# Sharing out the rests of 59 tiles, and moving softmax operations, in the scores stage

## The edit

VectorE makes the rests (and adds the bias) of 53 tiles instead of 44, GpSimd those of 6 instead of 15. The gathers signal in two groups, the first 60 edge tiles and the last 19. A generator on VectorE does the softmax operations that need no late gather, one step in each of the tiles from 48 on: the comparisons of keys, the masks made from them, and the sum and the leaky ReLU of the first 60 edge tiles. Behind the tiles VectorE does the same for the last 19 edge tiles alone. TensorE takes its first softmax step behind product 53, its first late one, where it took it behind product 45, its second. `Halves`, `add_halves`, `turn_blocks` and `pause` are unchanged helpers.

```diff
--- before.py
+++ after.py
@@ -2065,13 +2065,13 @@
         part = [st.sb(f"part{n}", [P, NET, 2 * HEADS]) for n in range(2)]
         raw = st.sb("raw", [P, NET, HEADS])
         scores = st.sb("scores", [P, GROUPS * GT, HEADS])
-        gathered = st.slots(st.dma_sem, "gathered", 2)
+        gathered = [st.slots(st.dma_sem, f"gathered{part_of}_", 2) for part_of in ("early", "late")]
         p_w = st.ps("p_w")
         for w, _ in turned_weights:
             w.use(st, p_w)
 
         tiles = [t for t in range(NT) if t % 4]
-        BY_DVE = 44
+        BY_DVE, EARLY = 53, 60
         xt, out = st.slots(st.sb, "xt", 4, [P, D]), st.slots(st.sb, "out", 4, [P, D])
         xf, xf_made = st.slots(st.sb, "xf", 2, [P, KC, P]), st.sem("xf_made")
         xT = Halves(st, "xT", [P, KC, P])
@@ -2185,7 +2185,7 @@
                         if m >= BY_DVE:
                             nc.tensor.matmul(p_out[m % 2][:, :], pick[:, :], bias_rows[:, :], start=True, stop=False)
                         add_halves(nc, p_out[m % 2][:, :], xT, m % 2, w_halves, m < BY_DVE).then_inc(product, 1)
-                        if m > BY_DVE:
+                        if m >= BY_DVE:
                             next(softmax, None)
                 for _ in softmax:
                     pass
@@ -2220,7 +2220,7 @@
                     for n, lst in enumerate(("src_list", "dst_list")):
                         nc.gpsimd.indirect_dma_start(out=part[n][:, t, :], in_=uv[:, :], out_offset=None,
                                                      in_offset=bass.IndirectOffsetOnAxis(ap=c[lst][:, t:t + 1], axis=0))\
-                            .then_inc(gathered[n], 16)
+                            .then_inc(gathered[t >= EARLY][n], 16)
                 pool.wait_ge(xT.made, BY_DVE)
                 for n in range(BY_DVE, len(tiles)):
                     pool.wait_ge(xf_made, n - BY_DVE + 1)
@@ -2258,7 +2258,29 @@
                     ins = V.tensor_copy(of_tile(key, j), p_s[j])
                 ins.then_inc(keys_read, 1)
 
+                def without_scores():
+
+                    V.memset(same_p[:, 0:1], 0.0)
+                    V.memset(same_n[:, GE - 1:GE], 0.0)
+                    dve.wait_ge(keys_read, 1)
+                    V.tensor_tensor(same_p[:, 1:GE], key[:, 1:GE], key[:, 0:GE - 1], ALU.is_equal)
+                    then(V.tensor_tensor(same_n[:, 0:GE - 1], key[:, 1:GE], key[:, 0:GE - 1], ALU.is_equal))
+                    yield
+                    V.tensor_scalar(with_p[:, :], same_p[:, :], -1.0, BIG, ALU.add, ALU.mult)
+                    then(V.tensor_scalar(with_n[:, :], same_n[:, :], -1.0, BIG, ALU.add, ALU.mult))
+                    yield
+                    for n in range(2):
+                        dve.wait_ge(gathered[0][n], 16 * EARLY)
+                    then(V.tensor_tensor(raw[:, 0:EARLY, :], part[0][:, 0:EARLY, 0:HEADS],
+                                         part[1][:, 0:EARLY, HEADS:], ALU.add))
+                    yield
+                    then(V.scalar_tensor_tensor(scores[:, 0:EARLY, :], raw[:, 0:EARLY, :], 0.2, raw[:, 0:EARLY, :],
+                                                ALU.mult, ALU.max))
+
+                preparing = without_scores()
                 for n in range(BY_DVE + 1):
+                    if n >= BY_DVE - 5:
+                        next(preparing, None)
                     if n < BY_DVE:
                         dve.wait_ge(xT.hi_made, n + 1)
                         wait(dve, product, n - 1)
@@ -2271,18 +2293,14 @@
                         V.tensor_tensor(out[m % 4][:, :], p_out[m % 2][:, :], bias[:, :], ALU.add).then_inc(out_made, 1)
 
                 for n in range(2):
-                    dve.wait_ge(gathered[n], 16 * NET)
-                then(V.tensor_tensor(raw[:, :, :], part[0][:, :, 0:HEADS], part[1][:, :, HEADS:], ALU.add))
-                then(V.scalar_tensor_tensor(scores[:, 0:NET, :], raw[:, :, :], 0.2, raw[:, :, :], ALU.mult, ALU.max))
+                    dve.wait_ge(gathered[1][n], 16 * (NET - EARLY))
+                then(V.tensor_tensor(raw[:, EARLY:, :], part[0][:, EARLY:, 0:HEADS], part[1][:, EARLY:, HEADS:], ALU.add))
+                then(V.scalar_tensor_tensor(scores[:, EARLY:NET, :], raw[:, EARLY:, :], 0.2, raw[:, EARLY:, :],
+                                            ALU.mult, ALU.max))
                 for j in range(GT):
                     ins = V.tensor_copy(key_in[:, j, :].rearrange("p (g h) -> p g h", h=HEADS), scores[:, j::GT, :])
                 ins.then_inc(ready, 1)
 
-                V.memset(same_p[:, 0:1], 0.0)
-                V.memset(same_n[:, GE - 1:GE], 0.0)
-                dve.wait_ge(keys_read, 1)
-                V.tensor_tensor(same_p[:, 1:GE], key[:, 1:GE], key[:, 0:GE - 1], ALU.is_equal)
-                then(V.tensor_tensor(same_n[:, 0:GE - 1], key[:, 1:GE], key[:, 0:GE - 1], ALU.is_equal))
                 dve.wait_ge(turned, 1)
                 for j in range(GT):
                     ins = V.tensor_copy(of_tile(sT, j), p_s[j])
@@ -2326,8 +2344,6 @@
                     then(V.tensor_copy(nears[:, :], p_col))
 
 
-                V.tensor_scalar(with_p[:, :], same_p[:, :], -1.0, BIG, ALU.add, ALU.mult)
-                then(V.tensor_scalar(with_n[:, :], same_n[:, :], -1.0, BIG, ALU.add, ALU.mult))
                 V.tensor_tensor_scan(fwd[:, :], with_p[:, :], sT[:, :], -BIG, ALU.add, ALU.max)
                 then(V.tensor_tensor_scan(bwd[:, ::-1], with_n[:, ::-1], sT[:, ::-1], -BIG, ALU.add, ALU.max))
                 ends_of_groups(True)
```

## The program it belongs to

```python
def _L2_gnn_ref(x, edge_index, Ws, Wb, a_w, a_b):
    v_src, v_tgt = (edge_index[0], edge_index[1])
    ...
    for h in range(Ws.shape[0]):
        Wx = x @ Ws[h] + Wb[h]
        d = Wx.shape[-1]
        s = Wx[v_tgt] @ a_w[h, :d] + Wx[v_src] @ a_w[h, d:] + a_b[h]
        s = jax.nn.leaky_relu(s, negative_slope=0.2)
        alpha = _segment_softmax(s, v_tgt, n)
        outs.append(jax.ops.segment_sum(alpha[:, None] * Wx[v_src], v_tgt, num_segments=n))
```

## Where the time went without the edit

| | |
|---|---|
| time, median of 3 runs | 3837.05 us (3835.3 to 3838.2) |
| profiled execution: time, span | 3832.15 us, 3830.5 us |
| granted TensorE clock, mean | 0.934 |
| share of the span busy: TensorE, VectorE, ScalarE, GpSimd | 87%, 69%, 37%, 52% |

### Its profile

The page is one execution under the profiler, slowest core; times in us unless marked ns, Lnnn a source line. Parts: engine busy times, 40 slices in busy tenths (PEclk is TensorE's granted clock), DMA queues, the critical chain, the costliest instruction groups (busy, mean ns, idle before and its releaser), DMA issues. The chain is left out here.

```text
span 3830.5 us, 61755 instructions
## 1 busy us (share of the span) xinstructions
PE 3324.5 (87%) x15228; PEld 2487.9 (65%) x15228; DVE 2630.1 (69%) x5868; ACT 1406.4 (37%) x3144; POOL 2002.1 (52%) x2301
## 2 busy tenths in 40 slices
PE   6999999939999799999777999588796669975999
PEld 4888888826666577777523887577684137741777
DVE  5333333339999599999823998799343768853899
ACT  0111111108999566666533111355212112221222
POOL 1111111156666399999754776334574657754332
PEclk9999999969999899999888999677798989998999
DMA  3333333355555344444297666577452979978898
GB/s 115 119 116 116 116 116 116 116 159 151 162 161 163 119 139 144 143 142 142 90 286 255 210 217 195 188 256 251 124 169 82 315 268 305 309 278 308 273 295 266
DMA packets 400003, 717.77 MB, mean 187 GB/s; under 512 B 101226, under 2 KB 103833, under 8 KB 399770
## 3 DMA queue, kind: packets, MB, share of 16 engines
q1 hardware_dynamic: 333610, 524.76, 41.4%
q0 software_dynamic: 66288, 191.78, 16.5%
HBM read 421.49 MB, written 294.76 MB: 187 GB/s over the span
## 5 line engine op out<-in xcount | busy, mean ns | idle before, releaser
L445 DVE TENSOR_TENSOR sort_res<-sort_p_out,sort_bias 128x512 f32<-128x512 f32 x158 | 109.3, 692 | 390.2 <-PE sort_p_out L242 390.2
L242 PE MATMUL sort_p_out<-sort_w_lo,sort_xT_hi 128*128 128x512 f32 x948 | 371.1, 391 | 0.0
L242 PE MATMUL sort_p_out<-sort_w_hi,sort_xT_hi 128*128 128x512 f32 x948 | 370.6, 391 | 0.0
L548 POOL CAST sort_pos_i<-sort_rank 125x1 int32 (+1 forms) x80 | 17.0, 212 | 570.4 <-DVE sort_rank L434 513.6
L242 PE MATMUL sort_p_out<-sort_w_hi,sort_xT_lo 128*128 128x512 f32 x948 | 271.7, 408 | 0.0
L242 PEld LDWEIGHTS sort_p_out<-sort_w_lo,sort_xT_hi 128*128 128x128 f32 x948 | 178.2, 188 | 40.3
L242 PEld LDWEIGHTS sort_p_out<-sort_w_hi,sort_xT_hi 128*128 128x128 f32 x948 | 178.1, 188 | 39.8
L1903 POOL TENSOR_TENSOR heads_xt<-heads_xt,heads_shift_row 128x512 f32<-128x512 f32 x79 | 106.3, 1348 | 185.8 <-DMA heads_xt<-x 158.4
L520 ACT COPY sort_res<-sort_p_out 128x512 f32<-128x512 f32 x79 | 46.4, 587 | 415.1 <-PE sort_p_out L242 415.1
L242 PEld LDWEIGHTS sort_p_out<-sort_w_hi,sort_xT_lo 128*128 128x128 f32 x948 | 166.6, 189 | 26.4
L927 DVE COPY sums_res<-sums_p_sum 128x512 f32<-128x512 f32 x158 | 107.7, 690 | 90.4 <-DMA sums<-sums_res 61.7
(11 more groups left out here) (469 smaller groups left out, 10672.9 us busy)
## 6 DMA issues: line engine op xcount, KB each, us to landing
sums<-sums_res SPq DMA_DIRECT2D x237, 256.0 KB, 4.4
from_src<-sort_res SPq DMA_DIRECT2D x79, 256.0 KB, 2.0
from_dst<-sort_res SPq DMA_DIRECT2D x79, 256.0 KB, 2.6
from_x<-sort_res SPq DMA_DIRECT2D x79, 256.0 KB, 2.0
sums<-messages_res SPq DMA_DIRECT2D x79, 256.0 KB, 2.0
update_fx<-from_x SPq DMA_DIRECT2D x79, 256.0 KB, 2.6
x<-update_res SPq DMA_DIRECT2D x79, 256.0 KB, 3.8
conv_xt<-x SPq DMA_DIRECT2D x79, 256.0 KB, 3.0
```

The lines of the kernel that those rows point to most:

```text
L242: ins = nc.tensor.matmul(out, x_half[:, i, :], w_half[:, j, :], start=n == 0, stop=n == len(products) - 1)
L445: nc.vector.tensor_tensor(res[n][s % 2][:, :], p_out[n][:, :], bias[n][:, :], ALU.add)\
```

## Forecast, written ahead of the run

The softmax chain was taken to set the stage's end: 58.9 us less 12 of waits and 2.5 of operations is 44.4, ending near 2949.5 instead of 2973.5, 24 us gained; 3813 us forecast, range 3805 to 3822.

## Timing with the edit

The edit saved 0.65% of the run time.

The changed kernel takes 3809.74 us (median, 3807.43 to 3814.56) against 3836.18 us (3833.26 to 3838.2) for the kernel before: 26.4 us less, a ratio of 0.9935 with a 95% interval of 0.9922 to 0.9947.

The account below looks back on a forecast made before the run.

Parts of the forecast that it names:

- That nine tiles at 3.25 us fit into the gap: TensorE's 28.3 us wait before the late products: nine more tiles on VectorE take 29 us and just fill it.
- That the six late products are then through some 39 us earlier: TensorE's stage end: six tiles left at about 2904, not fifteen, at 4.4 us each, through near 2930.
- That the operations put between the tiles fit into VectorE's waits: VectorE's tiles: inserted softmax operations, some 1.7 us a tile in four tiles, should fit into its waits.
- That the softmax chain on VectorE, which starts with the last gathers, then sets the end: End of the stage: the chain, no longer the late products and their stores, ends it, near 2949.5.
- That the chain shrinks from 58.9 to 44.4 us: Softmax chain on VectorE: 12 us saved in waits for TensorE and about 2.5 in moved operations.
- the three waits for TensorE that were priced: VectorE's chain: waits of 8.0, 5.5 and, ahead of the last copies, 5.6 us, 19.1 in all; 7 left.
- That the waits for both early groups of transposes shorten: VectorE's chain: waits of 8.0 and 5.5 us for the first two groups shorten while products still interleave.
- That the later transposes find TensorE free: End of the chain: the later transposes meet no products on TensorE; the wait ahead of the last copies was 5.6 us.
- That the chain starts when it did: Start of VectorE's softmax chain: with the last gathers, at 2904.75 before, so 44.4 us end near 2949.5.

## Review

### Why the prediction held in its range and where its sum was off

The main cause is the gap that the nine tiles fill. Before, TensorE waited 28.3 us for GpSimd, which was still issuing gathers and made its rests (the low halves of the tiles) only then. Fifteen products, the late ones, were left behind that wait; they and their stores ended the stage. With 53 tiles on VectorE instead of 44, and no other edit, the stage, from its first gather to the next stage's first memset, fell from 271.9 to 247.7 us and the time to 3812.9 us. With every other part of the change but 44 tiles, the stage was 270.4 us and the time 3831.7 us, against 3833.35 before. The whole change has a stage of 245.0 us.

- **That nine tiles at 3.25 us fit into the gap:** right. VectorE's pace stayed at 3.25 us a tile over 53 tiles, and the first late product followed without a wait.
- **That the six late products are then through some 39 us earlier:** right. The last one was copied out 228.3 us into the stage instead of 268.7.
- **That the operations put between the tiles fit into VectorE's waits:** right, but three were priced too high. The prediction had 1.7 us in each of four tiles; they took about 1.55, 0.9, 0.65 and 0.65 us.
- **That the softmax chain on VectorE, which starts with the last gathers, then sets the end:** right. The next stage opened 0.92 us behind the chain instead of 10.0 us. With all 59 tiles on VectorE the products were through sooner, yet the stage was 258.2 us, because the chain began 18 us later.
- **That the chain shrinks from 58.9 to 44.4 us:** mis-sized; it measured 40.2. The change took out 18.7 us, not 14.5, in three parts. VectorE's idle time in the chain, waits for ScalarE included, fell from 22.4 to 9.3 us, that is 13.1; the three waits for TensorE that were priced fell from 19.1 to 5.8, where 7 was forecast. Operations moved or shortened took out 3.5 us (two masks 0.95, two comparisons 1.55, a shorter sum and leaky ReLU 1.0), where 2.5 was forecast because the comparisons were taken as hidden in a wait. And a term was missing: six operations of VectorE in the chain were lengthened by GpSimd's rests before and four after, each by about 1 us, which gives 2.1. This part came with GpSimd's fewer rests, six instead of fifteen, and was not forecast.
- **That the waits for both early groups of transposes shorten:** half right. The wait for the turned scores fell from 5.5 to 0.9 us. Of the two waits for the rows, the first grew from 1.8 to 2.7 us: in both kernels the transposes stand behind a product that was running, and VectorE came to them earlier in it, 1.2 us into the product instead of 2.1. The second fell from 6.2 to 0.7, since the products were through.
- **That the later transposes find TensorE free:** right, but they ran slower. The last five took 1.33 us, against 0.71 us before. The granted clock was 1.00 from 2904 to 2932 us, with products running, 0.81 from 2932 to 2938, with TensorE busy for 0.6 of the 6 us, and 0.50 behind that, the lower level of 1.2 GHz. In the kernel before, with products beside the chain, it was 1.00 (2932 to 2964 us). The wait for them still fell, from 5.6 to 1.4 us.
- **That the chain starts when it did:** off by 0.8 us. It began 203.9 us into the stage instead of 203.1.

The sum for the stage is then 18.7 - 0.8 + 9.1 (the gap between the chain's end and the next stage, 10.0 to 0.9) = 27.0 us, where 24 was forecast, with the chain's end taken for the stage's. The 4.2 us by which the chain shrank beyond the forecast were partly offset by its later start and by the 0.9 us left behind it. The 3 us that the stage was off are within the scatter of the times (3807.4 to 3814.6 us for the changed kernel), so that 3809.7 came where 3813 was forecast says nothing of the sum's parts; the stages do.

Of the change's smaller parts, TensorE's step one product earlier takes 1.7 us off the stage (246.0 with it and 53 tiles, 247.7 without), and the operations moved on VectorE another 1.0. These come from one profile each; the times, 3812.9 us for the share alone, 3816.5 with the step and 3809.7 for the whole change, do not order them.

### What to carry to other kernels

Where an engine issues a long list of gathers and has other work queued behind it, read when the list ends, and give just so much of that work to another engine as fills the time until then: 53 tiles here, while 59 cost 12 us against it because they delayed the next chain. Work that is taken off a chain counts where that chain ends the stage: with 44 tiles, the moved operations and TensorE's earlier step made the chain 6.7 us shorter and the stage only 1.5, in one profile, and the time showed no difference that can be told, since the products ended the stage. Where operations of GpSimd run beside a chain on VectorE, price the chain with some lengthened operations.

### What the runs showed of the hardware

Scans and elementwise operations of VectorE on SBUF take about 1 us more when they start under a rest of GpSimd. In the changed kernel's timeline:

```profile
2912.82 2.10 POOL L2228 TENSOR_TENSOR scores_xT_lo<-scores_xf,scores_xT_hi 128x512 fp32r<-128x512 f32 x1 [3.49 <-ACT scores_xf L2205]
...
2913.76 2.52 DVE L2348 TENSOR_TENSOR_SCAN scores_bwd<-scores_with_n,scores_sT 128x640 f32<-128x640 f32 x1
...
2920.99 1.41 POOL L2228 TENSOR_TENSOR scores_xT_lo<-scores_xf,scores_xT_hi 128x512 fp32r<-128x512 f32 x1 [3.02 <-ACT scores_xf L2205]
...
2921.28 1.40 DVE L2331 TENSOR_TENSOR_SCAN scores_row<-scores_link,scores_row 1x128 f32<-1x128 f32 x1
...
2925.95 1.50 POOL L2228 TENSOR_TENSOR scores_xT_lo<-scores_xf,scores_xT_hi 128x512 fp32r<-128x512 f32 x1 [3.55 <-ACT scores_xf L2205]
...
2926.32 1.47 DVE L2355 TENSOR_SCALAR scores_tmp<-scores_with_p 128x640 f32<-128x640 f32 x1
```

Each of the three operations of VectorE starts while a rest runs and ends 0.3 to 1.4 us behind the rest's end. With all tiles on VectorE, and so no rest on GpSimd, the same three take 1.47, 0.41 and 0.49 us. That run has no products beside the chain either, but in the changed kernel an operation between two rests kept its length while products still ran: the next scan of the row, at 2922.60, took 0.39 us. The scan over one partition of 128 elements pays as much as those over 128 partitions. Copies of one column are not held: in the kernel before, four that started from 2920.31 to 2920.50, under a rest that ran from 2919.76 to 2921.36, took 0.14 to 0.15 us, as elsewhere. With fifteen rests six operations of the chain were lengthened in the kernel before, and seven with the moved operations and 44 tiles; with six rests it was four in each of the three kernels with 53 tiles; without rests it was none. It goes the other way too: the rest at 2912.82 began under a scan that was running, and took 2.10 us where one that meets nothing takes 1.29 (at 2916.68).

The Trainium skill, SBUF — State Buffer, Who interferes with whom, says that VectorE and GpSimd share one pair of ports, that an operation of VectorE with two inputs in SBUF contends with an instruction of GpSimd that reads SBUF, and that so does one of VectorE in a mode that uses both of its ports: "Whoever issues first gets the shared pair for the whole instruction; the other fully blocks". The trace agrees: the scan of one partition, which takes 0.41 us by itself, ends at 2922.68, only 0.28 us behind the rest that was ahead of it.

The issue of a gather is longer beside the moved operations as well. In the changed kernel's timeline of GpSimd, the issue of a gather that meets the comparisons on VectorE (2887.58 to 2889.13) is longer than its neighbours:

```profile
2886.46 0.94 POOL L2221 DMA_INDIRECT scores_part<-uv,all_dst_list  x1 [0.30 <-issue]
2887.71 1.51 POOL L2221 DMA_INDIRECT scores_part<-uv,all_src_list  x1 [0.30 <-issue]
2889.52 0.94 POOL L2221 DMA_INDIRECT scores_part<-uv,all_dst_list  x1 [0.30 <-issue]
2890.77 1.05 POOL L2221 DMA_INDIRECT scores_part<-uv,all_src_list  x1 [0.30 <-issue]
```

The second longer issue, at 2890.77, meets the masks (2890.81 to 2891.70). With the moved operations and 44 tiles three issues were longer, 1.42 us beside the comparisons, 1.23 beside the masks and 1.23 beside the early sum. In the kernel before, in the two with 53 tiles and no operation moved, and with all 59 tiles, where the moved operations come behind the last gather, none of the 158 issues took over 0.98 us. The two longer issues of the changed kernel add 0.57 and 0.11 us ahead of the last gather, for which the chain then waits 0.80 us. With 53 tiles and no operation moved the chain began 203.5 to 203.6 us into the stage, with the moved ones 203.9 us. That is a loss of some 0.3 us, but the list of gathers alone differs by 0.9 us between profiles without the moved operations (199.4 to 200.3 us from its first issue to its last), so this loss is not shown apart from scatter.
